# Input projection of a graph network: the order of ScalarE's passes over the groups, and the sort stages after which VectorE inverts a deviation

## The chip, the cores and the metric

The kernel runs on one core of one Trainium2 chip. The metric is the device time of one execution in microseconds. Of the kernel before, three runs are given: 6558.5, 6559.76 and 6561.11 us, median 6559.76 us. One further execution was profiled; it took 6568.46 us, with a span of 6566.5 us from its first to its last instruction.

## The reference

The reference takes 6250 nodes of 256 features, 100,000 edges (`src`, `dst`) and a second list of 131,072 edges. In short:

```
x = x + gnn(layernorm(x), src, dst)     # h = layernorm(x) @ W_in + b_in; four layers of (h + msg) @ Wl[l] + ..., relu, layernorm
x = x + ffn(layernorm(x), edge_index)   # attention over edges that scores four experts, two of them for each node
```

Each of the four layers sums, for every node, the scaled rows of its neighbours. So the kernel first sorts both edge lists by node. The change touches only the part that runs beside this sort: the layernorm of `x`, the projection `h = layernorm(x) @ W_in + b_in`, and `u = h @ Wl[0]`, which is the first layer's product taken ahead of its sums.

## The kernel before

The program is a row of stages with a barrier of all engines between each two: constants, the sort (`sort_lists`), the cells (`list_cells`), the first table rows (`first_rows`), the four layers (`gnn_layers`), then attention and experts. The change is within `sort_lists` and within `project_input`, whose programs run inside the same block.

**The sort on VectorE.** Both lists lie as 128 partitions by 1024 keys each. VectorE sorts in a bitonic network. The first ten phases (k = 1 to 10) have 1 + 2 + ... + 10 = 55 stages over both lists together; a stage is one minimum (L280) and one maximum (L281) over 128 x 1024 results. Ahead of each phase stands a sign change (L286; L294 and L295 for phase 10), and behind the 55 stages two more (L307), which release TensorE. The remaining phases 11 to 17 need the keys turned: TensorE transposes them into PSUM (L229), ScalarE copies half of them out (L246), VectorE runs some stages, TensorE turns them back (L235), ScalarE copies (L250), and VectorE runs ten more stages. All of them go list by list.

**The input projection beside it.** The 49 blocks of 128 nodes are 7 groups of 7 blocks (`GRP`, `NG`). For group i:

- ScalarE, `statistics(i)`: seven copies with a running sum (L712), the mean (L715), seven squares with a running sum (L718), the deviation (L724), which is signalled as `std_ready`.
- VectorE, `inverse(i)` (L804 to L811): six small instructions that make 1/deviation and the shift, signalled as `rstd_ready`. They stand in VectorE's own order, written out by hand: before, after stages 3, 10, 17, 24, 31, 38 and 45 for i = 0 to 6. `inverse(i)` waits for `std_ready` of group i, and the sort stages behind it wait with it.
- ScalarE, `normalise(i)`: seven instructions (L730), once `rstd_ready` of i is there; then `norm_ready`.
- For both halves k of the features: TensorE transposes seven blocks (L770, `turn(i, k)`) into one PSUM pair, ScalarE copies it out (L737).
- For both halves m: TensorE multiplies by `W_in` (L778, `project(i, m)`) into another PSUM pair, ScalarE copies it out with bias and sum (L861).
- TensorE multiplies by `Wl[0]` (L787, `multiply(i)`) into four PSUM banks, ScalarE copies them to `u` (L748, `store(i)`). `multiply(i)` waits until `store(i - 1)` has emptied these banks.

Each engine runs its instructions strictly in the order in which they are written. In iteration i TensorE's order is: `turn(i, 0)`, `project(i-1, 0)`, `turn(i, 1)`, `project(i-1, 1)`, `multiply(i-2)`. ScalarE's order before is: `statistics(i+1)`, `normalise(i)`, `turn(i, 0)`, `project(i-1, 0)`, `turn(i, 1)`, `project(i-1, 1)`, `store(i-2)`. ScalarE comes to the copies of the sort's phases 11 to 17 only after the last `store`, and TensorE to their transposes too.

Of the kernel before, what the change touches and what calls it, by code (L numbers as in the profile page):

```python
# [20 lines left out]
DC = D // P  # L21
LAYERS = 4
GRP = 7
NG = NB // GRP
# [36 lines left out]
SET = 2 * CH  # L61
# [104 lines left out]
def sort_lists(nc, t, region, u, src, dst, edge_index, x, W_in, b_in, Wl):  # L166
# [10 lines left out]
    with ExitStack() as c:  # L177
# [74 lines left out]
        @block.vector  # L252
        def _(ve):
            v = nc.vector
            ch = Chain(ve, dv)

            beside.set_eps(ve, v)
            v.memset(node[:, 0, :], OUTSIDE)
            v.memset(other[:, 0, :], 0).then_inc(clear, 1)

            ve.wait_ge(part_ready, SET + 1)
            ch.link(v.tensor_scalar(gray[:, 1:2], gray[:, 0:1], 1, None, ALU.arith_shift_right))
            ch.link(v.tensor_tensor(gray[:, 1:2], gray[:, 0:1], gray[:, 1:2], ALU.bitwise_xor))
            for i in range(BITS - FREE):
                v.tensor_scalar(bit[:, i:i + 1], gray[:, 1:2], i, 1, ALU.arith_shift_right, ALU.bitwise_and)
            ch.link(v.tensor_scalar(bit[:, 7:8], gray[:, 0:1], 1, None, ALU.bitwise_and))
            v.tensor_scalar(sign[:, 0:8], bit[:, :], -2.0, 1.0, ALU.mult, ALU.add)
            ch.link(v.tensor_scalar(sign[:, 8:9], bit[:, 7:8], 2.0, -1.0, ALU.mult, ALU.add))

            ve.wait_ge(edges_in, 16 * 6)  # L270
            flat = lambda x: x.rearrange("p l s -> p (l s)")
            v.tensor_scalar(flat(node), flat(node), float(OUTSIDE), float(FIELD_BASE + (KEY_BASE >> FIELD)), ALU.min, ALU.add)
            ch.link(v.tensor_scalar(flat(other), flat(other), float(N - 1), float(FIELD_BASE), ALU.min, ALU.add))
            ch.link(v.tensor_scalar(flat(node), flat(node), FIELD, None, ALU.logical_shift_left))
            ch.link(v.tensor_tensor(flat(bufs[0]).bitcast(I32), flat(node), flat(other), ALU.bitwise_or))

            def stage(out, x, stride, high=None):
                low = pairs(x, stride)[:, :, 0, :]
                high = pairs(x, stride)[:, :, 1, :] if high is None else high_of(high, stride)
                v.tensor_tensor(pairs(out, stride)[:, :, 0, :], low, high, ALU.min)  # L280
                return v.tensor_tensor(pairs(out, stride)[:, :, 1, :], low, high, ALU.max)  # L281

            def negate_for(x, phase):
                w = 1 << phase
                mid = x.rearrange("p (n s) -> p n s", s=2 * w)[:, :, w // 2:3 * w // 2] if phase > 1 else pairs(x, w)[:, :, 1, :]
                return v.tensor_scalar(mid, mid, -1.0, None, ALU.mult)  # L286

            at, stages = 0, 0
            for k in range(1, FREE + 1):
                if k < FREE:  # L290
                    ch.link(negate_for(flat(bufs[at]), k))
                else:
                    half = bufs[at].rearrange("p l (a s) -> p l a s", a=2)
                    v.tensor_scalar(half[:, :, 0, :], half[:, :, 0, :], sign[:, 7:8], None, ALU.mult)  # L294
                    ch.link(v.tensor_scalar(half[:, :, 1, :], half[:, :, 1, :], sign[:, 8:9], None, ALU.mult))  # L295
                for j in reversed(range(k)):
                    ch.link(stage(flat(bufs[1 - at]), flat(bufs[at]), 1 << j))
                    at = 1 - at
                    stages += 1
                    if stages % GRP == 3 and stages // GRP < NG:  # L300
                        beside.inverse(ve, v, ch.link, stages // GRP)

            at = [at, at]

            def negate(l, k):
                x = bufs[at[l]][:, l, :]
                v.tensor_scalar(x, x, sign[:, k - FREE:k - FREE + 1], None, ALU.mult).then_inc(signed[l], 1)  # L307

            for l in range(LISTS):
                negate(l, FREE)  # L310
            for n, k in enumerate(phases):
                for l in range(LISTS):
                    ve.wait_ge(turned_sb[l], SET + n + 1)
                    for j in reversed(range(k - FREE)):
                        first = j == k - FREE - 1
                        x = turned_ps(l) if first else bufs[at[l]][:, l, :]
                        at[l] = 1 - at[l]
                        last = stage(bufs[at[l]][:, l, :], x, 1 << j, high_turned[:, l, :] if first else None)
                        if j > 0:
                            ch.link(last)  # L320
                    last.then_inc(rows_done[l], 1)
                for l in range(LISTS):
                    ve.wait_ge(back_sb[l], SET + n + 1)
                    for j in reversed(range(FREE)):
                        first = j == FREE - 1
                        x = back_ps(l) if first else bufs[at[l]][:, l, :]
                        at[l] = 1 - at[l]
                        ch.link(stage(bufs[at[l]][:, l, :], x, 1 << j, high_back[:, l, :] if first else None))
                    if k < BITS:
                        negate(l, k)  # L330
            t.sorted = bufs[at[0]]
# [331 lines left out]
def project_input(nc, t, c, sem, space, u, ps, x, W_in, b_in, Wl):  # L663
# [40 lines left out]
            load(i)  # L704

    def scalar(act):
        def statistics(i):
            act.wait_ge(x_in[i], 16)
            for j in range(GRP):
                if i > 0 and j == 0:  # L710
                    act.wait_ge(squared, SET + i)
                last = nc.scalar.activation(copied[:, j, :], xs[:, i * GRP + j, :], ACT.Copy, accum_out=total[:, i, j:j + 1])  # L712
            last.then_inc(total_ready, 1)
            act.wait_ge(total_ready, SET + i + 1)
            nc.scalar.activation(less_mean[:, i, :], total[:, i, :], ACT.Copy, scale=-1.0 / D).then_inc(mean_ready, 1)  # L715
            act.wait_ge(mean_ready, SET + i + 1)
            for j in range(GRP):
                last = nc.scalar.activation(squares[:, j, :], xs[:, i * GRP + j, :], ACT.Square, bias=less_mean[:, i, j:j + 1],  # L718
                                            accum_out=spread[:, i, j:j + 1])
            last.then_inc(squared, 1)  # L720
            act.wait_ge(squared, SET + i + 1)
            if i == 0:
                act.wait_ge(eps_ready, SET + 1)
            nc.scalar.activation(std[:, i, :], spread[:, i, :], ACT.Sqrt, scale=1.0 / D, bias=eps[:, 0:1]).then_inc(std_ready, 1)  # L724

        def normalise(i):
            act.wait_ge(rstd_ready, SET + i + 1)
            for j in range(GRP):
                xj = xs[:, i * GRP + j, :]
                last = nc.scalar.activation(xj, xj, ACT.Identity, scale=rstd[:, i, j:j + 1], bias=shift[:, i, j:j + 1])  # L730
            last.then_inc(norm_ready, 1)

        def turn(i, k):
            act.wait_ge(turned, SET + i * DC + k + 1)
            if i > 1:
                act.wait_ge(projected, SET + (i - 1) * DC)
            nc.scalar.activation(normT[:, i % 2, k, :], pair(0), ACT.Copy).then_inc(turned_sb, 1)  # L737

        def project(i, m):
            act.wait_ge(projected, SET + i * DC + m + 1)  # L740
            act.wait_ge(b_in_done, 16)
            if i > 1:
                act.wait_ge(made, SET + i - 1)
            copy_and_sum(nc, hT[:, i % 2, m, :], pair(2), i, t.col_sum[:, m, i:i + 1], 1.0, b[:, m:m + 1]).then_inc(projected_sb, 1)

        def store(i):
            act.wait_ge(made, SET + i + 1)
            nc.scalar.activation(u[:, i * GRP:(i + 1) * GRP, :].rearrange("p a b -> p (a b)"), made_ps, ACT.Copy).then_inc(stored, 1)  # L748

        statistics(0)  # L750
        for i in range(NG + 2):
            if i + 1 < NG:
                statistics(i + 1)
            if i < NG:
                normalise(i)
            for k in range(DC):
                if i < NG:
                    turn(i, k)
                if 0 <= i - 1 < NG:
                    project(i - 1, k)  # L760
            if i >= 2:
                store(i - 2)

    def tensor(pe):
        def turn(i, k):
# [1094 lines left out]
```

## Time and profile before

| what | value |
|---|---|
| median of three runs | 6559.76 us |
| profiled execution | 6568.46 us, span 6566.5 us |
| POOL busy | 4169.6 us (63% of the span) |
| PE busy | 3531.8 us (54%) |
| DVE busy | 2716.3 us (41%) |
| ACT busy | 2017.0 us (31%) |
| mean granted TensorE clock | 0.739 |

DVE is VectorE, ACT is ScalarE, PE is TensorE's matmuls, POOL is GpSimd. The shares are means over all stages, and the stages have different limits: the sort and the input projection take up the first 500 us or so, the four layers most of the rest. A wait in this first stretch can be judged only from the rows of that stretch.

### The profile page before, as it was taken

What the parts mean: (1) busy time and instruction counts of PE and PEld (TensorE: products, weight loads), DVE (VectorE), ACT (ScalarE), POOL (GpSimd) and SP (SyncE); (2) the same over time, 40 slices, a digit from 0 to 9 for tenths busy, and PEclk for the clock granted to TensorE, in tenths of its full rate; (3) what the DMA queues carried; (4) which work ended last, traced back from release to release, by engine and by line L of the source; (5) the groups of instructions that cost most, each with busy time, mean ns of one, the idle gap of its engine ahead of it and who ended that gap; (6) DMA issues with size and microseconds to landing.
All of it is one profiled execution on the core that took longest, in us unless ns stands there. A gap on an engine that the chain in (4) does not pass through costs nothing. (4 is left out here: it accounts for less than half of the span.)

```text
span 6566.5 us, 60301 instructions
## 1 busy us (share of the span) xinstructions
PE 3531.8 (54%) x11172; PEld 2654.7 (40%) x11173; DVE 2716.3 (41%) x6807; ACT 2017.0 (31%) x4828; POOL 4169.6 (63%) x4384
## 2 busy tenths in 40 slices
PE   3412555655565565656656556556534566666520
PEld 2311444444444444544444444444423344444310
DVE  8794333334533333533333343333355122222226
ACT  5101333333433333433333343333332111111100
POOL 0005777777577777277777727777744777777771
PEclk8655777777877777877777777777776888888755
DMA  1003333333333333233333323333324222222244
GB/s 54 0 0 112 105 105 104 105 104 93 111 105 105 104 104 105 77 107 105 105 105 105 104 79 105 105 105 105 104 65 126 37 42 42 42 42 42 42 108 153
DMA packets 322264, 569.27 MB, mean 87 GB/s; under 512 B 85192, under 2 KB 213616, under 8 KB 322016
## 3 DMA queue, kind: packets, MB, share of 16 engines
q0 software_dynamic: 189632, 431.11, 24.7%
q1 hardware_dynamic: 132512, 136.89, 6.3%
q8 instruction: 35, 0.57, 0.0%
q14 instruction: 85, 0.70, 0.0%
HBM read 487.05 MB, written 80.66 MB: 86 GB/s over the span
## 5 line engine op out<-in xcount | busy, mean ns | idle before, releaser
L965 POOL DMA_INDIRECT region<-gnn_table,gnn_idx x3136 | 2977.9, 950 | 1241.3 <-issue 954.8
L1078 PE MATMUL g_ps<-region,g_hot 128*128 x6656 | 2321.7, 525 | 1638.5 <-SPq L944 1603.2
L1078 PEld LDWEIGHTS g_ps<-region,g_hot 128*128 128x128 f32 x6656 | 1786.7, 275 | 2173.5 <-issue 1794.0
L1145 DVE TENSOR_TENSOR region<-region,g_ps 128x256 f32 x3328 | 1399.8, 421 | 2436.6 <-PE g_ps L1078 1984.5
L976 ACT ACTIVATE g_away<-iota_f,gnn_node 128x128 f32<-128x128 f32 x3328 | 1017.3, 388 | 2473.0 <-PE g_ps L1078 2459.9
L1469 POOL DMA_INDIRECT x_got<-gat_table,gat_idx x1024 | 981.1, 958 | 312.2 <-issue 312.2
L1530 PE MATMUL x_ps<-region 128*128 128x448 f32 x896 | 411.8, 620 | 385.4 <-ACT region L1580 380.3
L982 ACT ACTIVATE g_hot<-g_away 128x1024 f32<-128x1024 f32 x416 | 439.6, 1057 | 13.1
L1530 PEld LDWEIGHTS x_ps<-region 128*128 128x128 f32 x896 | 194.8, 221 | 589.5 <-ACT region L1580 399.9
L1633 DVE TENSOR_TENSOR x_e<-x_got,x_adst 128x128 f32<-128x128 f32 x32 | 9.7, 305 | 956.8 <-DMA x_got<-gat_table,gat_idx 956.8
L1542 PE MATMUL x_ps<-region 128*128 128x256 f32 x1568 | 344.5, 380 | 25.0 <-DVE region L1663 25.0
L1542 PEld LDWEIGHTS x_ps<-region 128*128 128x128 f32 x1568 | 298.9, 191 | 74.9 <-issue 35.5
L468 POOL MEMSET region<- 128x128 f32 x1 | 0.2, 207 | 490.3 <-POOLq L454 490.3
L1584 ACT ACTIVATE x_factor<-x_gap 128x256 f32<-128x256 f32 x32 | 13.3, 416 | 871.5 <-DVE x_gap L1644 871.5
L280 DVE TENSOR_TENSOR region<-region 128x512 f32<-128x512 f32 (+1 forms) x223 | 183.7, 824 | 7.6
L281 DVE TENSOR_TENSOR region<-region 128x512 f32<-128x512 f32 (+1 forms) x223 | 182.1, 817 | 0.0
L1580 ACT ACTIVATE region<-x_ps,x_b 128x896 f32<-128x896 f32 x112 | 109.9, 1006 | 186.2 <-PE x_ps L1530 185.8
L1098 PE MATMUL g_ps<-region 128*128 128x256 f32 x588 | 139.4, 397 | 28.4 <-ACT region L1027 28.4
L1286 POOL DMA_INDIRECT slots<-rows,start_slot x49 | 53.2, 1087 | 137.8 <-DVE rows L1318 123.6
L1098 PEld LDWEIGHTS g_ps<-region 128*128 128x128 f32 x588 | 115.7, 200 | 49.0 <-issue 32.6
L1003 ACT ACTIVATE region<-region,dinv 128x256 f32<-128x256 f32 x196 | 81.1, 503 | 109.8 <-DVE region L1145 76.5
L1138 DVE SCALAR_TENSOR_TENSOR region<-g_bias,root,region 128x256 f32 x196 | 95.1, 485 | 36.5 <-DVE region L1145 35.1
(346 smaller groups left out, 2036.8 us busy)
## 6 DMA issues: line engine op xcount, KB each, us to landing
region<-gnn_table,gnn_idx POOLq DMA_INDIRECT x3136, 2.8
gnn_table<-region SPq DMA_DIRECT2D x28, 896.0 KB, 4.4
y<-region SPq DMA_DIRECT2D x28, 896.0 KB, 4.2
region<-y SPq DMA_DIRECT2D x28, 896.0 KB, 11.5
x_got<-gat_table,gat_idx POOLq DMA_INDIRECT x1024, 2.4
res<-x_run SPq DMA_DIRECT2D x32, 384.0 KB, 2.7
region<-in_x SPq DMA_DIRECT2D x7, 896.0 KB, 10.3
a_xg<-in_x SPq DMA_DIRECT2D x7, 896.0 KB
```

What stands on the lines that cost most here:

```text
L280: v.tensor_tensor(pairs(out, stride)[:, :, 0, :], low, high, ALU.min)
L281: return v.tensor_tensor(pairs(out, stride)[:, :, 1, :], low, high, ALU.max)
L965: gp.indirect_dma_start(out=got[:, n % GOT_RING, :], out_offset=None, in_=table, in_offset=bass.IndirectOffsetOnAxis(ap=t.gnn_idx[:, n:n + ...
L976: last = nc.scalar.activation(away[:, k, j, :], t.iota_f[:, :], ACT.Abs, bias=t.gnn_node[:, bass.ds(col + j, 1)])
L982: nc.scalar.activation(hot[:, k, :, :].rearrange("p a b -> p (a b)"), away[:, k, :, :].rearrange("p a b -> p (a b)"), ACT.Relu, scale=-1.0 ...
L1078: last = nc.tensor.matmul(half(4 * k, j), hot[:, k, j, :], got[:, bass.ds(slot[j], 1), :].rearrange("p a b -> p (a b)"), start=True, stop= ...
L1098: last = nc.tensor.matmul(half(4, j), hT[:, i % 2, k, j * P:(j + 1) * P], wl[:, k, :], start=(k == 0), stop=(k == DC - 1))
L1145: ins = v.tensor_tensor(m, m, half(4 * k, j), ALU.add)
L1469: gp.indirect_dma_start(out=got[:, n % RING, j, :], out_offset=None, in_=table, in_offset=bass.IndirectOffsetOnAxis(ap=t.gat_idx[:, n * C ...
L1530: last = nc.tensor.matmul(ps[:, 2 * (m % 2) + f, 0:HALF], w1[:, q, k, m * P:(m + 1) * P], t.yT[:, k, i * TOK + f * HALF:i * TOK + (f + 1) ...
L1542: last = nc.tensor.matmul(y_ps(j), hidden[:, u % 2, m, j * P:(j + 1) * P], w2[:, u % EXPERTS, m, :], start=(m == 0), stop=(m == HM - 1))
L1580: nc.scalar.activation(hidden[:, u % 2, m, :].rearrange("p (a b) -> p a b", a=2), ps[:, 2 * (m % 2):2 * (m % 2) + 2, 0:HALF], ACT.Gelu, bi ...
```

## The change

ScalarE's `statistics(i)` is split in two, `sums_of(i)` (copies with a sum, and the mean) and `squares_of(i)` (squares with a sum, and the deviation). The first two groups' statistics and `normalise(0)` stand ahead of the loop. In iteration i the order becomes: `turn(i, 0)`, `store(i-3)`, `sums_of(i+2)`, `project(i-1, 0)`, `turn(i, 1)`, `squares_of(i+2)`, `project(i-1, 1)`, `normalise(i+1)`; `store(6)` stands behind the loop. TensorE's order is untouched. VectorE's `inverse(i)` stands after stages 3, 8, 15, 22, 29, 36 and 43. No instruction is added or taken away.

```diff
@@ sort_lists, VectorE
             at, stages = 0, 0
+            after_stage = [3] + [GRP * i + 1 for i in range(1, NG)]
             for k in range(1, FREE + 1):
@@
-                    if stages % GRP == 3 and stages // GRP < NG:
-                        beside.inverse(ve, v, ch.link, stages // GRP)
+                    if stages in after_stage:
+                        beside.inverse(ve, v, ch.link, after_stage.index(stages))
@@ project_input, ScalarE
-        def statistics(i):
+        def sums_of(i):
             act.wait_ge(x_in[i], 16)
+            if i > 0:
+                act.wait_ge(squared, SET + i)
             for j in range(GRP):
-                if i > 0 and j == 0:
-                    act.wait_ge(squared, SET + i)
                 last = nc.scalar.activation(copied[:, j, :], xs[:, i * GRP + j, :], ACT.Copy, accum_out=total[:, i, j:j + 1])
             last.then_inc(total_ready, 1)
             act.wait_ge(total_ready, SET + i + 1)
             nc.scalar.activation(less_mean[:, i, :], total[:, i, :], ACT.Copy, scale=-1.0 / D).then_inc(mean_ready, 1)
+
+        def squares_of(i):
             act.wait_ge(mean_ready, SET + i + 1)
...
-        statistics(0)
+        for i in range(2):
+            sums_of(i)
+            squares_of(i)
+        normalise(0)
         for i in range(NG + 2):
+            if i < NG:
+                turn(i, 0)
+            if i >= 3:
+                store(i - 3)
+            if i + 2 < NG:
+                sums_of(i + 2)
+            if 0 <= i - 1 < NG:
+                project(i - 1, 0)
+            if i < NG:
+                turn(i, 1)
+            if i + 2 < NG:
+                squares_of(i + 2)
+            if 0 <= i - 1 < NG:
+                project(i - 1, 1)
             if i + 1 < NG:
-                statistics(i + 1)
-            if i < NG:
-                normalise(i)
-            for k in range(DC):
-                if i < NG:
-                    turn(i, k)
-                if 0 <= i - 1 < NG:
-                    project(i - 1, k)
-            if i >= 2:
-                store(i - 2)
+                normalise(i + 1)
+        store(NG - 1)
```

## Rows read from the trace of the kernel before

**Rows 1.** Waits, 0 to 260 us: who waited for whom, total, times, longest

```profile
DVE region L280 <- ACT region L246: 40.0, 2, 39.9
...
DVE in_var L806 <- ACT in_std L724: 17.1, 2, 10.6
```

**Rows 2.** Busy time by stretch: length, engines (instructions), granted clock, DMA share, GB/s

```profile
226.00:470.00 244.00, 49.42 (x208) 39.36 (x208) 237.50 (x370) 15.84 (x27) 0.00 (x0) 0.51 0.00 0
```

**Rows 3.** Timeline, DVE, 120 to 226 us: start, duration, what [idle before, releaser]

```profile
129.44 0.17 DVE L806 TENSOR_SCALAR in_var<-in_spread 128x7 f32<-128x7 f32 x1 [6.46 <-ACT in_std L724]
...
157.78 0.17 DVE L806 TENSOR_SCALAR in_var<-in_spread 128x7 f32<-128x7 f32 x1 [10.61 <-ACT in_std L724]
...
225.47 0.69 DVE L280 TENSOR_TENSOR region<-sort_ps,region 128x512 f32<-128x512 f32 x1 [39.87 <-ACT region L246]
```

**Rows 4.** Timeline, ACT, one iteration (i = 3) of the input projection

```profile
92.93 0.41 ACT L712 ACTIVATE region<-region 128x256 f32<-128x256 f32 x1
...
96.09 0.51 ACT L718 ACTIVATE region<-region,in_less_mean 128x256 f32<-128x256 f32 x1
...
99.88 3.53 ACT L730 ACTIVATE region<-region,in_shift,in_rstd 128x256 f32<-128x256 f32 x7
105.26 0.92 ACT L737 ACTIVATE region<-sort_ps 128x896 f32<-128x896 f32 x1 [1.84 <-PE sort_ps L770]
110.17 1.01 ACT L861 ACTIVATE region<-sort_ps,in_b 128x896 f32<-128x896 f32 x1 [3.99 <-PE sort_ps L778]
...
114.69 1.01 ACT L861 ACTIVATE region<-sort_ps,in_b 128x896 f32<-128x896 f32 x1 [2.62 <-PE sort_ps L778]
...
120.73 1.66 ACT L748 ACTIVATE u<-sort_ps 128x1792 f32<-128x1792 f32 x1 [4.94 <-PE sort_ps L787]
```

**Rows 5.** Timeline, PE, the same iteration (i = 3)

```profile
103.47 1.75 PE L770 MATMUL sort_ps<-ident_f,region 128*128 128x128 f32 x7 [12.14 <-ACT region L730]
...
109.96 0.93 PE L770 MATMUL sort_ps<-ident_f,region 128*128 128x128 f32 x7
111.41 3.25 PE L778 MATMUL sort_ps<-region 128*128 128x512 f32 x8 [0.52 <-ACT region L861]
114.49 6.21 PE L787 MATMUL sort_ps<-region 128*128 128x256 f32 x28
```

**Rows 6.** Timeline, DVE: ends of stages 8, 36 and 43, and the last inverse

```profile
43.56 1.23 DVE L280 TENSOR_TENSOR region<-region 128x1024 f32<-128x1024 f32 x1
...
117.49 0.69 DVE L286 TENSOR_SCALAR region<-region 128x1024 f32<-128x1024 f32 x1
...
142.41 1.23 DVE L280 TENSOR_TENSOR region<-region 128x1024 f32<-128x1024 f32 x1
...
158.70 0.17 DVE L811 TENSOR_TENSOR in_shift<-in_less_mean,in_rstd 128x7 f32<-128x7 f32 x1
```

**Rows 7.** Timeline, ACT: the deviation of group 1; the last group is normalised

```profile
32.15 0.30 ACT L724 ACTIVATE in_std<-in_spread,in_eps 128x7 f32<-128x7 f32 x1
...
180.16 3.54 ACT L730 ACTIVATE region<-region,in_shift,in_rstd 128x256 f32<-128x256 f32 x7
```

**Rows 8.** Timeline, PE: the last group is turned; the sort's first transposes

```profile
183.75 1.76 PE L770 MATMUL sort_ps<-ident_f,region 128*128 128x128 f32 x7 [5.19 <-ACT region L730]
185.30 4.23 PE L778 MATMUL sort_ps<-region 128*128 128x512 f32 x8
...
223.71 1.97 PE L229 MATMUL sort_ps<-ident_f,region 128*128 128x128 f32 x16 [1.75 <-ACT u L748]
```

**Rows 9.** Busy time by stretch, in which the granted clock falls while PE idles

```profile
93.40:95.40 2.00, 0.00 (x0) 0.00 (x0) 1.97 (x3) 2.00 (x12) 0.00 (x0) 0.97 0.00 0
...
124.70:126.70 2.00, 0.00 (x0) 0.00 (x0) 0.00 (x0) 1.94 (x9) 0.00 (x0) 0.82 0.00 0
...
180.60:182.60 2.00, 0.00 (x0) 0.00 (x0) 1.97 (x3) 2.00 (x5) 0.00 (x0) 0.50 0.00 0
```

## The prediction

> **What bounds the kernel now.** The page's list by line puts nearly all time into the four layers, which GpSimd's gathers set, and says nothing on this change. So I read the waits of the first 260 us, then the timelines of VectorE, ScalarE and TensorE there. VectorE is the engine to follow: it carries the sort, and in the stretch after the one in question it is busy 237.5 of 244 us [rows 2]. Up to then it stands still for 56.9 us on ScalarE: 39.9 us for the first copy of phase 11 and 17.1 us in two waits for a deviation [rows 1]. In order of time: 6.46 us ahead of `inverse(5)`, 10.61 us ahead of `inverse(6)`, and 39.87 us from the end of the 55 stages until ScalarE has finished the whole projection and copies for the sort at last [rows 3]. What VectorE idles here the kernel loses, since everything behind the sort stands behind a barrier.
>
> Why is ScalarE late? In iteration 3 it first makes the next group's statistics (sums 92.93 to 96.09, 3.16 us; squares and deviation to 99.88, 3.79 us), then normalises (3.53 us), and then waits for TensorE at every step: 1.84, 3.99, 2.62 and 4.94 us, 13.4 us together, out of 29.5 us from 92.93 to the end of the store [rows 4]. TensorE in its turn idles 12.14 us before the iteration, while ScalarE makes statistics and normalises [rows 5]. The two take turns instead of overlapping. VectorE goes from stage 8 to stage 36 (28 stages, four inverses, the sign changes among them) in 117.49 - 43.56 = 73.93 us, 18.5 us for seven stages [rows 6]. An iteration of 29 us beside 18.5 us of sort: that is what grows into the stalls.
>
> **The change, part by part.** No instruction is added or removed on any engine, and no DMA moves; SP's and POOL's queues are untouched. The cost is all in order.
>
> *ScalarE's new iteration.* Count from T, the first transpose of `turn(i, 0)`, at the high clock: transposes 0.93 us, product 3.25 us, product with `Wl[0]` 6.21 us [rows 5]. ScalarE's copies cost 0.8 us (turn), 1.6 us (store) and 1.0 us (project) each when the next instruction overlaps their end [rows 4].
> TensorE: `turn(i, 0)` to T+0.9, `project(i-1, 0)` to T+4.1, `turn(i, 1)` to T+5.0.
> ScalarE: waits to T+1.0, copy to 1.8, `store(i-3)` to 3.4 (made long ago, no wait), sums to 6.5, copy of the product to 7.5, copy of the turn to 8.4, squares to 12.2, second product copy to 13.2, `normalise(i+1)` to 16.8.
> TensorE's second product needs the PSUM pair emptied at 7.5: it runs to T+10.9, and `multiply(i-2)` to T+17.1. So ScalarE could turn round in 16.8 us and TensorE in 17.1, against VectorE's 18.5. The added order has one price: TensorE waits some 2.6 us (5.0 to 7.6) for a copy that now stands behind the sums. It is hidden in the 1.4 us that TensorE has to spare in an iteration; a late start of T by the low clock (turn 1.75 instead of 0.93 us [rows 5]) takes 0.8 us of it. If that cover went, the excess would come once per full iteration.
>
> *The waits that are now earlier.* `inverse(i)` moves ahead by two stages (4.8 us) for i > 0. Its deviations: the first two groups' statistics keep their place, and group 1's is done at 32.45, 11 us before stage 8 ends at 43.56 [rows 6, 7]; from i = 2 on the statistics run two groups ahead, so the deviation lies a whole iteration before its inverse. VectorE's two stalls, 17.1 us, go. In their place ScalarE waits for VectorE's `rstd_ready`. It queues nothing behind this wait but its own next iteration and TensorE's `turn`.
>
> *What is late next.* From i = 3 on `normalise(i)` waits for `inverse(i)`: VectorE's stages pace the loop. Check that the others keep up: `inverse(5)` starts at 117.49, unchanged, since five inverses precede it in both orders, and takes 1.09 us (157.78 to 158.87) [rows 3, 6]. So `normalise(5)` runs 118.6 to 122.1 and T5 = 122.2. Iteration 5 has no statistics: ScalarE is through at T5+9.5 = 131.7, TensorE's `multiply(3)` at T5+14.7 = 136.9. `inverse(6)` stands after stage 43, whose end is 142.41 in the trace with one stall of 6.46 us before it: 135.95 now, result at 137.04 [rows 3, 6]. ScalarE is there 5.3 us early, TensorE is ready 3.7 us before its transposes (137.04 + 3.6 = 140.6). So `normalise(6)` starts at 137.07 instead of 180.16 [rows 7]: 43.1 us sooner.
>
> *The tail.* From there to the resumed sort the order of both engines is the old one but for `store(3)`, which now lies between two copies: turn copy to T+1.8, store to T+3.4, product done at T+4.1 at the earliest, so it is hidden, by 0.7 us. The rest is the same chain: 180.16 to 225.47, 45.3 us [rows 3, 7]. VectorE has done its 55 stages at 225.47 - 39.87 - 17.07 = 168.5 and waits; with the old tail it resumes at 182.4.
>
> *TensorE's clock in the tail.* Before, the last group began after 5.19 us of idling, with the granted clock at 0.50, which is the 1.2 GHz level; transposes took 1.76 and the product 4.23 us [rows 8, 9]. At the 2.4 GHz level they are 0.93 and 3.25 [rows 5]: 1.8 us less, all on the chain. The new idle time ahead of it is 3.7 us. Three falls can be timed: TensorE stopped at 91.33 (103.47 - 12.14), 120.70 and 178.56 [rows 5, 8], and the clock fell at 95.3 and 126.0 (0.97 is 94% of two microseconds at the high level, 0.82 is 64%) and by 180.60 [rows 9]: 4.0, 5.3 and 2.0 us after the stop. Two of three outlast 3.7 us; TensorE is also busier ahead of it than before. I take the high level: 44.9 us saved, the bounds for this term being 0 and 1.8.
> The Trainium skill ("TensorE: Matmul & The Clock Gate", section "HAM oscillation — how this bites in real kernels") warns that bursts of matmuls with waits between them lose the fast clock and each start slow again. The trace agrees for the iterations of before, each begun at 0.50 [rows 5, 9]; by that rule the last group would start slow again and the saving be 43.1 us.
>
> **Sum.** 43.1 + 1.8 = 44.9 us. Behind it no step changes: phases 11 to 17 are VectorE's [rows 2], and later stages start from barriers, so I carry the shift to the end. 6568.46 - 44.9 = 6523.6 us for the profiled execution; the median stands 8.7 us under the profiled time, so 6559.76 - 44.9 = 6514.9 us. Stages downstream are some 6000 us of gathers; a few us of scatter in them is what my own range allows.
>
> **The rivals.**
> *A, the clock has fallen before the last group.* Everything as above without the 1.8 us: 6516.7 us. For it: one fall of three came 2.0 us after the stop.
>
> *B, the loop is slower than VectorE.* The new 2.6 us wait within the iteration lets the clock fall, and the second product and `multiply` begin slow: about +3 us (products of 3.25 and 6.21 us, the slow level over some 3 us more, as 4.23 and 1.76 were together 1.8 over). 17.1 + 3 = 20.1 to 20.9 us exceeds 18.5. Iteration 2 starts at 43.56 + 18.5 + 1.1 + 3.6 = 66.7; three iterations of 20.9 give T5 = 129.4, T6 = 129.4 + 17.7 = 147.1 instead of 183.75, and the tail has 3 us more: 33.7 us saved, 6526 us. Against it: TensorE idled 1.75 us ahead of 223.71 and still did sixteen transposes in the time that seven took when slow [rows 8]. The page's rule above is a warning of just this kind.
>
> *C, slower than before: TensorE stays at 1.2 GHz through the woven loop.* The wait in each iteration and the short bursts never let it rise. Every burst then doubles: 1.75 + 6.5 + 1.75 + 6.5 + 12.4 = 28.9 us per iteration, T6 = 66.7 + 4 x 28.9 = 182.3, nothing gained there; and the tail pays for `multiply` three times (18.6), four products of 3.25 or 4.23 us (12.0) and a turn (0.8), 31 us. The kernel takes about 6590 us. It decides once the low level covers the whole tail and most of the loop. Against it: within a burst the clock rose in iteration 3 of before (turn 1.75 first, 0.93 next) after a longer idle than any now [rows 5].
>
> *D, the gain is not carried:* the layers' gathers absorb the shift, or the new order does not take effect. Within 13 us of before. Against: the barriers, and that both orders are static; nothing in the 5000 us behind depends on the clock time.
>
> **How the numbers follow.** Forecast 0.68, A 0.20, B 0.07, C 0.02, D 0.03. The likeliest gives 6514.9 us. The range: A and B lie above; scatter of later stages of some 5 us below: 6509 to 6526 us. Faster by over 0.2% (13 us, what a measurement of this kernel can tell from no change): the first three, 0.95; same 0.03; slower 0.02.
>
> **What would show it.** DVE's rows at L806 have no idle time; `inverse(6)` begins near 136.0, its L811 near 136.9; ACT's L730 rows come about 18.5 us apart from group 3 on, the last at 137.1; the wait ahead of the first L280 on `sort_ps` is 12 us instead of 39.87; it starts near 180.6 (182.4 under A, near 192 under B, over 250 under C). PE's last L770 pair has 0.93 or 1.76 us. The distance from there to the end of the span is unchanged at 6341 us. I am wrong if an L730 starts later than its inverse by over 1 us in groups 4 to 6, or if the span behind the sort differs by over 5 us.

## The result and the profile after

The changed kernel takes 6515.3 us (median of 6 runs, 6513.7 to 6519.6) against 6559.5 us for the kernel before, run beside it. The ratio is 0.9933 with a 95% interval of 0.9921 to 0.9946: 44.2 us, 0.67%, faster. The forecast was 6514.9 us. The interval is some 8 us wide to either side, so the medians alone can't tell the forecast from its nearest rival, 6516.7 us; the timelines have to. The profiled execution took 6519.6 us, with a span of 6517.8 us.

The timeline of VectorE after the change, at the rows that answer to [rows 3] and [rows 6] (the change moved the lines: L806 became L818, L811 became L823):

```profile
13.89 1.23 DVE L272 TENSOR_SCALAR region<-region 128x2048 int32<-128x2048 int32 x1 [4.61 <-DMA region<-in_dst]
...
116.85 0.17 DVE L818 TENSOR_SCALAR in_var<-in_spread 128x7 f32<-128x7 f32 x1
...
135.33 0.17 DVE L818 TENSOR_SCALAR in_var<-in_spread 128x7 f32<-128x7 f32 x1
...
166.50 1.42 DVE L308 TENSOR_SCALAR region<-region,sort_sign 128x1024 f32<-128x1024 f32 x2
...
181.68 0.69 DVE L280 TENSOR_TENSOR region<-sort_ps,region 128x512 f32<-128x512 f32 x1 [13.76 <-ACT region L246]
```

No inverse has idle time before it any more, and VectorE resumes the sort at 181.68 instead of 225.47, 43.8 us sooner. It still waits 13.76 us there. The first row shows a difference that has nothing to do with the change: VectorE began 0.62 us sooner than before (13.89 against 14.51), because the last edge list landed sooner. All of VectorE's times up to the last inverse are shifted by this. So below I give each kernel's resumed sort less its own start, "resume less start": 225.47 - 14.51 = 210.96 us before, 181.68 - 13.89 = 167.79 us after, 43.2 us of gain.

ScalarE's `normalise` after the change, groups 3 to 6:

```profile
81.75 3.55 ACT L733 ACTIVATE region<-region,in_shift,in_rstd 128x256 f32<-128x256 f32 x7 [1.09 <-DVE in_shift L823]
...
100.21 3.55 ACT L733 ACTIVATE region<-region,in_shift,in_rstd 128x256 f32<-128x256 f32 x7 [1.13 <-DVE in_shift L823]
...
117.96 3.55 ACT L733 ACTIVATE region<-region,in_shift,in_rstd 128x256 f32<-128x256 f32 x7 [1.08 <-DVE in_shift L823]
...
136.44 1.09 ACT L733 ACTIVATE region<-region,in_shift,in_rstd 128x256 f32<-128x256 f32 x2 [5.22 <-DVE in_shift L823]
```

The releaser has changed sides. Before, VectorE waited for ScalarE's deviation; now ScalarE waits for VectorE's shift, 1.1 us three times and 5.22 us for the last group. The starts lie 18.46, 17.75 and 18.48 us apart. So do VectorE's inverses: the two shown above start 18.48 us apart. VectorE sets the rhythm.

TensorE after the change, parts of iterations 3 and 4 and the start of the last group (L782 transposes, L790 product):

```profile
85.35 0.98 PE L782 MATMUL sort_ps<-ident_f,region 128*128 128x128 f32 x7 [0.83 <-ACT region L733]
...
89.18 0.93 PE L782 MATMUL sort_ps<-ident_f,region 128*128 128x128 f32 x7
93.00 4.94 PE L790 MATMUL sort_ps<-region 128*128 128x512 f32 x8 [2.89 <-ACT region L873]
...
103.82 0.97 PE L782 MATMUL sort_ps<-ident_f,region 128*128 128x128 f32 x7
...
107.64 0.93 PE L782 MATMUL sort_ps<-ident_f,region 128*128 128x128 f32 x7
111.46 3.25 PE L790 MATMUL sort_ps<-region 128*128 128x512 f32 x8 [2.89 <-ACT region L873]
...
140.05 0.98 PE L782 MATMUL sort_ps<-ident_f,region 128*128 128x128 f32 x7 [3.92 <-ACT region L733]
140.87 4.87 PE L790 MATMUL sort_ps<-region 128*128 128x512 f32 x8
```

The idle time ahead of groups 3 and 4 fell from 12.14 us [rows 5] to 0.8 us and none; ahead of the last group it is 3.92 us. The new wait within the iteration is 2.89 us. From group 3 on a product twice took 4.9 us instead of 3.2. What the clock did around these two, by stretch (length; busy time of PE, weight loads, DVE, ACT and POOL; granted clock; DMA share and GB/s):

```profile
91.00:93.00 2.00, 0.00 (x0) 0.03 (x1) 1.97 (x3) 1.97 (x8) 0.00 (x0) 1.00 0.00 0
93.00:95.00 2.00, 2.00 (x3) 0.94 (x4) 1.97 (x3) 2.00 (x7) 0.00 (x0) 0.58 0.00 0
...
138.00:140.00 2.00, 0.00 (x0) 0.00 (x0) 1.97 (x3) 1.99 (x5) 0.00 (x0) 1.00 0.00 0
140.00:141.00 1.00, 0.95 (x8) 0.96 (x9) 1.00 (x1) 0.00 (x0) 0.00 (x0) 1.00 0.00 0
141.00:142.00 1.00, 1.00 (x3) 0.40 (x2) 0.96 (x3) 0.93 (x2) 0.00 (x0) 0.56 0.00 0
142.00:144.00 2.00, 2.00 (x3) 0.67 (x2) 1.97 (x3) 1.54 (x1) 0.00 (x0) 0.50 0.00 0
144.00:146.00 2.00, 2.00 (x9) 1.28 (x8) 1.97 (x2) 0.23 (x1) 0.00 (x0) 0.87 0.00 0
```

Both times the clock was still high while TensorE idled, and fell to 0.50 (1.2 GHz) only when it worked again: within the first half microsecond of the product at 93.00, and about a microsecond after the last group had begun, behind its transposes, with TensorE fully busy.

### The profile page after: what moved, and what is told of

The parts are those of the page before. It is cut to its first block and busy times, and to the rows that moved or that the text cites. A ratio compares the mean times of both kernels' runs of the same rounds, so it can differ in the third digit from the quotient of the medians.

```text
span 6517.8 us, 60301 instructions
## 1 busy us (share of the span) xinstructions
PE 3532.3 (54%) x11172; PEld 2655.2 (41%) x11173; DVE 2715.0 (42%) x6807; ACT 2015.6 (31%) x4828; POOL 4169.6 (64%) x4384
## 5 line engine op out<-in xcount | busy, mean ns | idle before, releaser
L280 DVE TENSOR_TENSOR region<-region 128x512 f32<-128x512 f32 (+1 forms) x223 | 183.6, 823 | 7.6
```

## The experiments

They ran in three rounds, each beside runs of the kernel before. That kernel took 6566.5 us beside the first four, 6558.7 us beside the next four and 6560.8 us beside the last three. Ratios are to those. Below, "the weave" is the split statistics standing between the copies, and "the late copy" is `store` an iteration later; the change has both, and the earlier inverses.

**ScalarE's new order (weave and late copy) without the earlier inverses.**

```diff
-            after_stage = [3] + [GRP * i + 1 for i in range(1, NG)]
+            after_stage = [3, 10, 17, 24, 31, 38, 45]
```

> ScalarE's order as after the change, inverse(i) at the old stages 3, 10, 17, ..., 45. Theory (VectorE's stages pace the loop, and the last group's start is inverse(6) plus a fixed tail): the last inverse comes two stages later, 2 x 2.4 us, so the last group's first transpose starts 4.8 us after that of the changed kernel (140.05), near 144.9, and VectorE resumes the sort near 186.5 instead of 181.7; 39 us of the gain stay, median near 6520 us. Rival (the order on ScalarE alone makes the gain, the stages are decoration): VectorE resumes at 181.7, median 6515 us.

Measured: 6526.2 us, ratio 0.9939 (0.9926 to 0.9953). VectorE's resumed sort:

```profile
188.79 0.69 DVE L280 TENSOR_TENSOR region<-sort_ps,region 128x512 f32<-128x512 f32 x1 [19.66 <-ACT region L246]
```

Resume less start (15.08) is 173.7 us, 5.9 us later than in the changed kernel. 4.8 us of it are the two stages: the last group's first transpose comes that much later. The other 1.1 us are the clock: here the last group began at the low level (transposes 1.76, product 5.26 us), and from there to the resumed sort it takes 42.76 instead of 41.63 us. So ScalarE's order alone brings 37.3 of 43.2 us, and the last inverse moves the last group one for one.

**The earlier inverses without ScalarE's new order.**

```diff
-                    if stages % GRP == 3 and stages // GRP < NG:
+                    if stages in [3, 8, 15, 22, 29, 36, 43]:      # ScalarE's order as before
```

> ScalarE's order as before the change, inverse(i) at the new stages 3, 8, 15, ..., 43. Theory: the loop of before is paced by ScalarE and TensorE taking turns; only normalise(1) waited for its inverse (1.09 us), so VectorE resumes 1.1 us earlier than before, near 224.4, and its two stalls merely move (about 10.7 and 9.9 us instead of 6.5 and 10.6). Median within 2 us of 6559.5. Rival (the earlier inverses carry a good part of the 44 us): resumes 4.8 us earlier or more, near 220.

Measured: 6565.0 us, ratio 0.9999 (0.999 to 1.0009), no difference. VectorE's waits:

```profile
129.41 0.17 DVE L807 TENSOR_SCALAR in_var<-in_spread 128x7 f32<-128x7 f32 x1 [11.76 <-ACT in_std L725]
...
157.81 0.17 DVE L807 TENSOR_SCALAR in_var<-in_spread 128x7 f32<-128x7 f32 x1 [9.95 <-ACT in_std L725]
...
225.53 0.69 DVE L280 TENSOR_TENSOR region<-sort_ps,region 128x512 f32<-128x512 f32 x1 [35.13 <-ACT region L246]
```

The last two inverses come at the old times to a few hundredths of a microsecond, since the deviations do; only the idle time has moved (from 6.46 and 39.87 to 11.76 and 35.13 us). Resume less start is 211.0, as before. I had expected 1.1 us of gain from the one wait of `normalise(1)`. The second group did start 0.8 us sooner (52.27 against 53.07), but its product met the low clock longer (5.14 against 4.71 us), and the rest went in later rounds the same way (the third group 0.37 us sooner, its product 3.99 against 3.78 us). By itself this half of the change is worth nothing: it pays only once ScalarE is fast enough.

**The copy of u back in its own iteration**, ahead of `normalise(i+1)`; the weave and the earlier inverses stay.

```diff
-            if i >= 3:
-                store(i - 3)
...
             if 0 <= i - 1 < NG:
                 project(i - 1, 1)
+            if i >= 2:
+                store(i - 2)
             if i + 1 < NG:
                 normalise(i + 1)
-        store(NG - 1)
```

> Statistics woven as after the change, but the copy of u back in its iteration: store(i-2) behind project(i-1, 1), ahead of normalise(i+1). Theory: ScalarE then waits for multiply(i-2) in every iteration from 2 on and normalises only afterwards, 17.3 + 1.6 + 3.6 = 22.5 us a round against VectorE's 18.5: last group's first transpose at 154.5 to 156 instead of 140.05, VectorE resumes at 196 to 198, median near 6530 us. Rival (the weave alone makes the gain): resumes at 181.7.

Measured: 6536.5 us, ratio 0.9955 (0.9939 to 0.997). ScalarE's timeline:

```profile
106.08 1.66 ACT L751 ACTIVATE u<-sort_ps 128x1792 f32<-128x1792 f32 x1 [3.91 <-PE sort_ps L798]
107.64 3.54 ACT L733 ACTIVATE region<-region,in_shift,in_rstd 128x256 f32<-128x256 f32 x7
...
128.78 1.66 ACT L751 ACTIVATE u<-sort_ps 128x1792 f32<-128x1792 f32 x1 [3.91 <-PE sort_ps L798]
```

One round is 22.7 us (106.08 to 128.78), those beside it 21.5 and 21.6 us. The last group starts at 155.53 and VectorE resumes at 198.46, 183.6 less start: 15.8 us later than in the changed kernel. The wait for the product and the store itself stand ahead of `normalise`, with TensorE idle.

**The statistics in one piece at the head of the iteration**, one group ahead as before; the late copy and the earlier inverses stay.

```diff
-        for i in range(2):
-            sums_of(i)
-            squares_of(i)
-        normalise(0)
+        sums_of(0)
+        squares_of(0)
         for i in range(NG + 2):
+            if i + 1 < NG:
+                sums_of(i + 1)
+                squares_of(i + 1)
             if i < NG:
+                normalise(i)
                 turn(i, 0)
             if i >= 3:
                 store(i - 3)
-            if i + 2 < NG:
-                sums_of(i + 2)
...
-            if i + 2 < NG:
-                squares_of(i + 2)
...
-            if i + 1 < NG:
-                normalise(i + 1)
```

> The copy of u an iteration later as after the change, but the statistics in one piece and one group ahead, at the head of the iteration as before. Theory: statistics (7.0 us) and normalise (3.5 us) stand on ScalarE's path with TensorE idle, 22 to 23 us a round: last group's first transpose near 158.5, VectorE resumes near 200, median near 6534 us. Rival (the late copy of u makes the gain): resumes at 181.7. With the run of the other half: if the two parts were independent, what each lacks would add up to the 44 us; since each alone leaves the loop slower than VectorE's 18.5 us, I expect each half to bring 25 to 29 us, more than half of the whole.

Measured: 6537.2 us, ratio 0.9955 (0.9939 to 0.997), resume less start 182.7 us: 14.9 us later than in the changed kernel. TensorE's groups 3 to 5 begin:

```profile
96.58 1.75 PE L778 MATMUL sort_ps<-ident_f,region 128*128 128x128 f32 x7 [5.53 <-ACT region L733]
...
118.27 1.75 PE L778 MATMUL sort_ps<-ident_f,region 128*128 128x128 f32 x7 [5.55 <-ACT region L733]
...
141.05 1.75 PE L778 MATMUL sort_ps<-ident_f,region 128*128 128x128 f32 x7 [5.54 <-ACT region L733]
```

The rounds are 21.7 and 22.8 us, about as worked out. The end came 3 us sooner than I had put it: the last group began at 156.98, 1.5 us sooner, and with no idle time ahead of it it ran at the high level and took 39.87 us to the resumed sort. The two parts aren't additive: with the earlier inverses in both, the weave with the old place of the copy brings 27.4 us of 43.2, the late copy with the old statistics 28.3 us. Each takes the round from 29 to 22 us or so; both together go below 18.5, and there VectorE cuts the gain off.

**The last inverse later (stage 47), and earlier (stage 41).**

```diff
-            after_stage = [3] + [GRP * i + 1 for i in range(1, NG)]
+            after_stage = [3, 8, 15, 22, 29, 36, 47]      # the other kernel: 41 in place of 47
```

> The changed kernel with inverse(6) after stage 47 instead of 43. Theory (the end follows the last inverse one for one): four stages of 2.4 us and the sign changes of phase 10 (1.4 us) later, 11.0 us: the last group's first transpose near 151, VectorE resumes near 192.7. Rival (ScalarE or TensorE is what the last group waits for): less than the 5 to 6 us by which ScalarE is early is lost at first, so it resumes by 187.

> The changed kernel with inverse(6) after stage 41 instead of 43, 4.8 us earlier. Theory: ready near 131.6, normalised by 135.2, then TensorE is next: multiply(3) ends at 136.0, so the last group begins at 136.0 instead of 140.05 with no idle time before it. If the low clock in the changed kernel's last group (product 4.87 us) came from its 3.9 us of idling, the product now takes 3.2 us and VectorE resumes near 176.0; if it has another cause, near 177.7.

Measured, late: 6526.0 us (one run); resume less start 194.10 - 14.14 = 180.0, 12.2 us later than in the changed kernel: 11.0 for the stages and 1.1 for the clock. ScalarE waited 15.6 us for this inverse. The start of the last group follows it one for one.

Measured, early: 6509.1 us, ratio 0.9924 (0.9911 to 0.9938). TensorE's last group:

```profile
130.69 6.21 PE L799 MATMUL sort_ps<-region 128*128 128x256 f32 x28
136.73 0.93 PE L782 MATMUL sort_ps<-ident_f,region 128*128 128x128 f32 x7
137.49 3.17 PE L790 MATMUL sort_ps<-region 128*128 128x512 f32 x8
```

No idle time, and the product takes 3.17 us again. Resume less start is 176.60 - 13.98 = 162.6 us, 5.2 us sooner: the last group starts 3.4 us sooner less start (136.73 - 13.98 against 140.05 - 13.89), where `multiply(3)` stops it, and from there to the resumed sort it takes 39.87 instead of 41.63 us. These 1.8 us are the clock term of the prediction, here earned. So the slow product in the changed kernel came with the idle time ahead of the group.

**All inverses earlier.**

```diff
-            after_stage = [3] + [GRP * i + 1 for i in range(1, NG)]
+            after_stage = [3, 8, 14, 21, 28, 35, 40]
```

> The changed kernel with inverse(i) after stages 3, 8, 14, 21, 28, 35 and 40. Theory: now ScalarE and TensorE pace the loop, since VectorE is ahead of them by a stage or more: rounds of 17.1 to 18.3 us, the last group's first transpose at 132 to 134, VectorE resumes near 173.7, 8 us before the changed kernel, and idles 6 us instead of 13.8; median near 6507 us. Rival (ScalarE and TensorE cannot go faster than now): resumes at 176, as with the last inverse alone.

Measured: 6507.0 us, ratio 0.9921 (0.9908 to 0.9935). Resume less start 175.51 - 14.01 = 161.5 us, 6.3 us sooner than the changed kernel, not 8. TensorE has no idle time ahead of groups 3 to 6 now, but behind the 2.89 us wait its second product is slow in both woven iterations:

```profile
92.10 4.94 PE L790 MATMUL sort_ps<-region 128*128 128x512 f32 x8 [2.89 <-ACT region L873]
...
110.51 4.90 PE L790 MATMUL sort_ps<-region 128*128 128x512 f32 x8 [2.89 <-ACT region L873]
```

Rounds are 17.1, 18.4 and 18.4 us (group starts at 67.45, 84.51, 102.92, 121.29). TensorE is the limit here, and what it loses is twice 1.7 us of clock. In the median this kernel and the one with only the last inverse early, 2 us apart, can't be told apart.

**The sort's first transposes ahead of `multiply(6)`.** As the kernel with all inverses early; TensorE's transposes of phase 11 and ScalarE's copies of them stand ahead of the last product and the last store (TensorE's part of the edit is shown).

```diff
+            if i == NG + 1:
+                pe.wait_ge(turned_sb, SET + NG * DC)
+                pe.wait_ge(projected_sb, SET + NG * DC)
+                before_last()
             if i >= 2:
                 multiply(i - 2)
```

> As the kernel with all inverses early, and phase 11's first transposes of the sort (TensorE) and their copies (ScalarE) stand ahead of multiply(6) and store(6), in the 1.85 us that TensorE waits there for store(5). Theory: VectorE gets phase 11's first stages some 9 us earlier and runs them beside multiply(6); its next stages wait for the last copy of u. The transposes back start 3 us sooner after the end of the projection. Median 3 us below the kernel with all inverses early, near 6504 us. Rival (the turn only displaces multiply(6)): no difference.

Measured: 6512.1 us, ratio 0.9928 (0.9914 to 0.9942): 5.1 us slower than with all inverses early, run beside it. TensorE's timeline:

```profile
157.17 6.21 PE L809 MATMUL sort_ps<-region 128*128 128x256 f32 x28
167.77 3.38 PE L229 MATMUL sort_ps<-ident_f,region 128*128 128x128 f32 x16 [4.39 <-DVE region L317]
170.95 6.47 PE L809 MATMUL sort_ps<-region 128*128 128x256 f32 x28
```

A miss. The projection had become early enough that VectorE, which ends its 55 stages at 168, was now the later one. The transposes wait 4.39 us for it and then take 3.38 instead of 1.97 us, and `multiply(6)` behind them waits too: less start it begins at 156.8 instead of 151.7, the same 5.1 us. I had named the 1.85 us that the move fills and not what would queue behind it.

**The same transposes directly behind `multiply(6)`**, beside the last store instead of behind it.

```diff
+        pe.wait_ge(turned_sb, SET + NG * DC)
+        pe.wait_ge(projected_sb, SET + NG * DC)
+        before_stored()                         # phase 11's transposes
         pe.wait_ge(stored, SET + NG)
```

> As the kernel with all inverses early, and TensorE's first transposes of the sort no longer wait for the last copy of u: they write four other PSUM banks, so they stand directly behind multiply(6) and ahead of the wait for the last store. Theory: TensorE's 1.75 us of idling before them goes, the transposes run beside store(6), and VectorE resumes 1.7 us sooner than with all inverses early, near 173.8; median 2 us lower. Unlike their place ahead of multiply(6), it cannot delay the projection when VectorE is the later one. Rival (ScalarE's store and copies then queue up): no gain.

Measured: 6507.7 us, ratio 0.9917 (0.9904 to 0.9931), the lowest ratio of all, but within the intervals of the two kernels above with 0.9921 and 0.9924. Resume less start is 172.52 - 14.21 = 158.3, 3.2 us sooner than with all inverses early. Of that 1.3 us are the move's, against 1.7 expected: the transposes begin 6.12 instead of 8.03 us behind the start of `multiply(6)`, but ScalarE's copies still queue behind its store, so that the last group's start and the resumed sort lie 38.58 instead of 39.87 us apart. The other 1.9 us came ahead of the last group, where one of the two second products stayed fast. In the median the 3 us can't be told from nothing.

**The sums behind the copy of the first product**, on top of that.

```diff
-            if i + 2 < NG:
-                sums_of(i + 2)
             if 0 <= i - 1 < NG:
                 project(i - 1, 0)
+            if i + 2 < NG:
+                sums_of(i + 2)
```

> As the kernel before it (first transposes beside the last store), and sums_of(i+2) stand behind ScalarE's copy of the first product instead of ahead of it. This takes away TensorE's wait of 2.9 us ahead of its second product, in which the clock fell in some iterations. Theory: ScalarE then waits for the first product instead, and it has no time for that: rounds of 17.5 us at the high clock and 20.3 us where the burst starts low, against 17.1 and 18.4; last group's first transpose 1.5 to 6 us later. Rival (the wait and the slow second product are what the woven loop pays): rounds shorter by the 1.7 us of the slow product, last group 3 us sooner.

Measured: 6510.6 us, ratio 0.9921 (0.9906 to 0.9937). The wait of 2.89 us and the slow second products are gone, and VectorE resumes 4.2 us later less start. The rounds tell why. Where TensorE starts high they are shorter, 17.2 us twice instead of 18.5. Where it starts low ScalarE now stands behind the slow first product: iteration 1 takes 19.5 us (49.93 to 69.43) instead of 15.8, and iteration 2 20.0 us (69.43 to 89.42) instead of 17.5. What iterations 3 and 4 win back makes up for iteration 2 and leaves the 3.7 us of iteration 1; the rest was there ahead of it. So the wait for the sums is the cheaper one here because the first two iterations start low.

**The changed kernel again.**

> The changed kernel once more, on the chip of the two runs beside it. Theory: VectorE's 55 stages start with the last edge list, and the landing time of that transfer shifts the whole first stretch by some tenths of a us from run to run; the resumed sort minus that start is 167.8 us again within 0.5 us if the clock falls within the last group again, up to 1.7 us less if it does not. Median some 8 to 10 us above the kernel with the first transposes beside the last store.

Measured: 6515.7 us, ratio 0.993 (0.9916 to 0.9943). Resume less start is 181.95 - 14.23 = 167.7, as in the first profile (167.8). This time the clock was low from the last group's first transpose (1.76 us) and its product took 4.00 us. The kernel with the transposes beside the last store is 8.1 us faster beside it, and it resumes the sort 9.4 us sooner less start.

## Why the prediction was right, and where it wasn't

- *What bounds the stretch.* VectorE's three idle times were the gain: they went from 56.9 us [rows 1] to 13.76 us, where the signs asked for 12: the 1.8 us between are the clock term below.
- *The round of the woven loop*, 16.8 us for ScalarE and 17.1 us for TensorE beside 18.5 us for VectorE: in the changed kernel TensorE's iteration 4, whose clock stayed high, ran from 103.82 to the end of its last product at 120.75, 16.9 us, and ScalarE was through its second copy 13.0 us after the start (put: 13.2). With a slow second product the round is 18.4 us. The wait inside it was put at 2.6 us and measured 2.89. One sentence of the sum is off: the 2.6 us are already in the 17.1, so the 1.4 us are what is left beside the wait, not what has to hide it.
- *The last inverse sets the last group.* Expected 135.95, measured 135.33; with the start 0.62 us sooner that is the same. ScalarE was put 5.3 us early and waited 5.22 us; TensorE 3.7 us and idled 3.92 us. Less start, the kernels with this inverse 4.8 and 11.0 us later began the last group 4.8 and 11.1 us later; 4.8 us earlier gave 3.4, since TensorE was next.
- *The tail of 45.3 us.* From `normalise(6)` at 136.44 to the resumed sort it is 45.24 us: the order within it changed and its length didn't.
- *The clock term, 1.8 us, is the step that failed.* I asked only whether the clock would fall within 3.7 us of idling. It fell later, under the running product: the transposes were fast, 0.98 instead of 1.76 us [rows 8], and the product slower, 4.87 instead of 4.23 us. Term measured: 0.1 us. Rival A was thus what happened in amount (43.2 us less start, against its 43.1), though not in the way it was put. A last group behind 3.9, 3.3 and 3.2 us of idling (the changed kernel twice, and ScalarE's order alone) paid each time, with 1.8, 1.7 and 2.9 us over 0.93 + 3.17; without idle time it paid nothing, in the six kernels that had none. In the first of the three the clock fell behind the transposes, in the other two the transposes were slow already (1.76 us). The trace of the kernel before holds two more falls than the three I counted, 4.1 and 4.2 us after the stop (at 67.9 and 153.3), so a fuller count would have spoken for the high level still more strongly.
  The page "TensorE: Matmul & The Clock Gate" of the Trainium skill, section "HAM oscillation — how this bites in real kernels", warns of groups that start slow after a wait. The traces agree for two of these three groups, with transposes of 1.76 us; the third started fast, 0.98 us, and paid later.
- *Rival B had a part of its mechanism right and its size wrong.* The clock did not fall in the wait within the iteration (1.00 from 91 to 93), but it did fall right behind it, once in the changed kernel (product at 93.00), at 1.7 us and not 3. The loop just had room: the next group began at 103.82, with no idle time ahead of it, as `normalise` ended at 103.76.
- *The sum hit the median within 0.4 us, which is partly luck.* The profiled execution, put at 6523.6 us, took 6519.6: the resumed sort gave 43.8 us, and the span behind it was 6336.1 us instead of 6341.0. That stretch was to be unchanged, and its difference stayed just under my bound of 5 us; but in ten of the experiments it lay between 6329 and 6342 us with no pattern that follows the changes. So a single profiled time can't carry a claim of a few microseconds here. The medians carry little more, as the single runs of one kernel lay up to 13 us apart (6507.4 to 6520.6 us). Differences of a few microseconds between the kernels above rest on their timelines.

Open: why the clock fell while TensorE was busy, and behind the 2.89 us wait of some iterations and not others. The rows show when it fell, not what decided it.

## What to carry to other kernels

When two engines take turns through one written order, count for each the work of a round without the waits, and set beside it the third engine that needs the result. Here 16.8 and 17.1 us stood beside 18.5, so the gain was cut off by the third engine, and each half of ScalarE's new order by itself (weave or late copy, with the earlier inverses) already brought more than half. Move a consumer's place earlier only once the producer is early: alone it moved idle time about and gained nothing, and a step moved ahead of critical work cost 5 us as soon as its own input was the later one.

## What the runs showed of the hardware that I had not expected

The granted clock of TensorE can fall after an idle time is over: high through 3.92 us of idling and the seven transposes behind it, then 0.50 from 141 to beyond 144 us with the engine fully busy. Behind the 2.89 us wait within an iteration, the product was slow in ten of sixteen cases (two in each of eight profiles), by 1.7 us each. Where it was looked at, in the changed kernel at 93.00, the clock was 1.00 through the wait and fell within the product. Behind the three idle times of 2.65 and 2.66 us ahead of a group, in the kernel with the sums behind the copy, nothing was slow.
